# Layer 1 of a two-layer graph network: the sum of a tile's weights moved ahead of other work in three engines' order

## The chip, the core and the metric

The kernel runs on one core of a Trainium2 chip. The metric is the device time of one execution in microseconds (us). An execution is one program, in which TensorE (PE), VectorE (DVE), ScalarE (ACT), GpSimd (POOL) and SyncE (SP) each work through their own list of instructions in order, and meet at semaphores.

## What is computed

Two layers of graph attention over 3125 nodes of 1024 features, with 50,000 edges, each layer behind a layer norm and a ReLU and added to its input. The change lies in the second one, called layer 1:

```python
def _L1_gnn_ref(x, W, a, src, dst):
    h = x @ W
    a_l, a_r = (a[0, :d], a[0, d:])
    al = h @ a_l
    ar = h @ a_r
    e = jnp.exp(-jax.nn.leaky_relu(al[src] + ar[dst], negative_slope=0.1))
    rowsum = jax.ops.segment_sum(e, src, num_segments=N)
    h_prime = jax.ops.segment_sum(e[:, None] * h[dst], src, num_segments=N)
    h_prime = h_prime / (rowsum[:, None] + EPS)
    return jax.nn.elu(h_prime)
```

The kernel exchanges two linear steps: it takes the weighted mean of the rows of the layer's input first, and multiplies the mean by W after that.

## The kernel before

Layer 1 is the function `collect`, which runs after everything else. The nodes are cut into 25 tiles of 128 (`TILES`). A tile's edges are laid out in five rounds (`RC`): four of the tile's own (`OWN`), and a fifth for edges that don't fit there. For each round POOL issues gathers of the rows at the other ends of the edges (indirect DMAs of 128 rows, four to a round, two to the fifth), into a ring of five slots and two more for fifth rounds. A slot is free again when PE has used it (`ring_free`).

A tile u then goes through these steps:

- DVE `weigh(r)` makes the exponents of round r = 5u + c in three steps (L1795, L1798, L1800); at a tile's first round it also makes the masks (`outside`). ACT's `weigh(r)` takes the exponential (L1661).
- PE `add_round(u, c)` multiplies weights and gathered rows and adds up in PSUM (`acc`, L1713), 16 recorded matmuls in an own round.
- DVE `sum_weights(u)` adds the weights of the five rounds to `w_sum` (L1807). PE `add_weights(u)` sums that over the partitions with a matmul against ones (L1723, `total_done`). DVE `invert(u)` makes `total` and its inverse (L1814, L1815). ACT `average(u)` scales `acc` by it: the mean rows (L1667).
- PE `turn(u, k)` transposes the mean rows in two halves (L1731); ACT `keep_high` copies a half out (L1673), DVE `split` makes the rest that the copy rounds off (L1819).
- PE `multiply(u, chunks)` multiplies by W in three products per chunk (L1745 to L1747). ACT and DVE `finish(u)` make the ELU and add the input (L1680, L1682, L1827, L1830); SP stores the tile and loads the next tile's input.

The order is written out by hand. Each engine runs through the same list of steps (u, c), u the tile and c the round, and does at each step what falls due there, in the order of the lines. DVE and ACT weigh two rounds ahead of PE (`AHEAD` = 2): at step (u, c) they weigh round 5u + c + 2, so at step (u, 4) round 1 of tile u + 1, and at step (u+1, 0) its round 2. PE at step (u, 4) adds round 4 and runs `multiply(u-1, (0, 1, 2))`, at step (u+1, 0) it adds round 0 of tile u + 1 and runs `multiply(u-1, (3, 4, 5))`. As an engine's list is worked off in order, a wait in it holds all that stands behind.

`add_weights(u)` waits for `w_summed`; `invert(u)` for `total_done`; `average(u)` for `inv_done`; `sum_weights(u)` for the exponentials of tile u's five rounds (`weighed`); `turn(u, 0)` for the mean rows; `add_round` for its gathers and its exponentials.

Of the kernel before, what the change touches and what calls it, by code (L numbers as in the profile page):

```python
# [27 lines left out]
TILES = -(-N // P)  # L28
# [21 lines left out]
RC = 5  # L50
# [1461 lines left out]
def collect(nc, w1, table1, x1_d, al_d, ident, idx1, idx1_first, loc1, iota, out):  # L1512
    RING = 5
    LASTS = 2
    AHEAD = 2
    EVEN = TAIL // 16 * 16
    with ExitStack() as ctx:
# [62 lines left out]
        def place(t, c):  # L1580

            return (OWN * t + c) % RING if c < OWN else RING + t % LASTS

        def fetched(t, c):

            return ring[:, place(t, c), :, :] if c < OWN else ring_last[:, t % LASTS, :, :]
# [14 lines left out]
        for r in range(TILES * RC):  # L1601
            t, c = divmod(r, RC)
# [4 lines left out]
        def steps():  # L1607

            return [(u, c) for u in range(TILES + 2) for c in range(RC)]
# [46 lines left out]
        @block.scalar  # L1656
        def _(act):
            def weigh(r):
                t, c = divmod(r, RC)
                act.wait_ge(masked, r + 1)  # L1660
                act.activation(weight[t % 2][:, c, :], weight[t % 2][:, c, :], ACT.Exp).then_inc(weighed, 1)  # L1661

            def average(t):
                act.wait_ge(inv_done, t + 1)
                if t >= 1:
                    act.wait_ge(turned_done, 2 * t)
                act.activation(mean[:, :], acc[t % 2][:, :], ACT.Copy, scale=inv[:, :]).then_inc(mean_done, 1)  # L1667

            def keep_high(t, k):
                act.wait_ge(turned_done, 2 * t + k + 1)  # L1670
                if t >= 1:
                    act.wait_ge(projected, t)
                act.activation(hT_high[:, k * half:(k + 1) * half, :].rearrange("p k n -> p (k n)"), tp[:, :], ACT.Copy)\  # L1673
                    .then_inc(high_done, 1)

            def finish(t):
                act.wait_ge(projected, t + 1)
                if t >= 1:
                    act.wait_ge(above_done, t)
                act.activation(below[:, :], mm[:, :], ACT.Relu, scale=-1.0).then_inc(below_done, 1)  # L1680
                act.wait_ge(below_done, t + 1)
                act.activation(below[:, :], below[:, :], ACT.Exp, scale=-1.0).then_inc(e_done, 1)  # L1682

            for r in range(AHEAD):
                weigh(r)
            for u, c in steps():
                if RC * u + c + AHEAD < RC * TILES:
                    weigh(RC * u + c + AHEAD)
                if RC * u + c < KC:
                    k = RC * u + c  # L1690
                    act.wait_ge(w_in[k % len(landing)], 16 * (k // len(landing) + 1))
                    act.activation(w_high[:, k, :], landing[k % len(landing)][:, :], ACT.Copy).then_inc(w_rounded, 1)
                if c == 0 and 1 <= u <= TILES:
                    average(u - 1)
                if c == 2 and 1 <= u <= TILES:
                    keep_high(u - 1, 0)
                if c == 2 and 2 <= u:
                    finish(u - 2)
                if c == 3 and 1 <= u <= TILES:
                    keep_high(u - 1, 1)  # L1700

        @block.tensor
        def _(pe):
            def add_round(t, c):
                r = RC * t + c
                if c == 0 and t >= 2:
                    pe.wait_ge(mean_done, t - 1)
                pe.wait_ge(gathered[place(t, c)], landings[r])
                pe.wait_ge(weighed, r + 1)
                wide = WIN if c < OWN else PAIR  # L1710
                for f in range(2):
                    for q in range(P // wide):
                        last = pe.matmul(acc[t % 2][q * wide:(q + 1) * wide, f * HALF:(f + 1) * HALF],  # L1713
                                         weight[t % 2][:, c, q * wide:(q + 1) * wide],
                                         fetched(t, c)[:, q, f * HALF:(f + 1) * HALF],
                                         start=c == 0, stop=c == RC - 1, skip_group_check=True)
                last.then_inc(ring_free, 1)

            def add_weights(t):
                pe.wait_ge(w_summed, t + 1)  # L1720
                if t >= 1:
                    pe.wait_ge(inv_done, t)
                pe.matmul(sums[:, 0:1], w_sum[:, :], ones[:, :], start=True, stop=True).then_inc(total_done, 1)  # L1723

            def turn(t, k):
                pe.wait_ge(mean_done, t + 1)
                pe.wait_ge(high_done, 2 * t + k)
                pe.wait_ge(low_done, 2 * t + k)
                for n in range(half):
                    c = k * half + n  # L1730
                    last = pe.transpose(tp[:, n * P:(n + 1) * P], mean[:, c * P:(c + 1) * P], ident[:, :])  # L1731
                last.then_inc(turned_done, 1)

            def multiply(t, chunks):
                for c in chunks:
                    if c % half == 0:
                        pe.wait_ge(high_done, 2 * t + c // half + 1)
                        pe.wait_ge(low_done, 2 * t + c // half + 1)
                    if c == 0 and t >= 1:
                        pe.wait_ge(above_done, t)  # L1740
                    if t == 0:
                        pe.wait_ge(w_split, KC)
                    for f in range(2):
                        cols = slice(f * HALF, (f + 1) * HALF)
                        pe.matmul(mm[:, cols], hT_high[:, c, :], w_high[:, c, cols], start=c == 0, stop=False)  # L1745
                        pe.matmul(mm[:, cols], hT_high[:, c, :], w_low[:, c, cols], start=False, stop=False)  # L1746
                        last = pe.matmul(mm[:, cols], hT_low[:, c, :], w_high[:, c, cols],  # L1747
                                         start=False, stop=c == KC - 1)
                if chunks[-1] == KC - 1:
                    last.then_inc(projected, 1)  # L1750

            pe.wait_ge(ones_set, 1)
            for u, c in steps():
                if u < TILES:
                    add_round(u, c)
                if c == 0 and 1 <= u <= TILES:
                    add_weights(u - 1)
                if c == 0 and 2 <= u:
                    multiply(u - 2, (3, 4, 5))
                if c == 1 and 2 <= u:  # L1760
                    multiply(u - 2, (6, 7))
                if c == 2 and 1 <= u <= TILES:
                    turn(u - 1, 0)
                if c == 3 and 1 <= u <= TILES:
                    turn(u - 1, 1)
                if c == 4 and 1 <= u <= TILES:
                    multiply(u - 1, (0, 1, 2))

        @block.vector
        def _(dve):  # L1770
# [39 lines left out]
            def invert(t):  # L1810
                dve.wait_ge(total_done, t + 1)
                if t >= 1:
                    dve.wait_ge(mean_done, t)
                then(dve.tensor_scalar(total[:, :], sums[:, 0:1], SUM_EPS, None, ALU.add), total_math)  # L1814
                then(dve.reciprocal(inv[:, :], total[:, :]), inv_done)  # L1815
# [18 lines left out]
            for r in range(AHEAD):  # L1834
                weigh(r)
            for u, c in steps():
                if RC * u + c + AHEAD < RC * TILES:
                    weigh(RC * u + c + AHEAD)
                if c == RC - 1 and u < TILES:
                    sum_weights(u)  # L1840
                if c == 0 and 1 <= u <= TILES:
                    invert(u - 1)
                if RC * u + c < KC:
                    k = RC * u + c
                    dve.wait_ge(w_rounded, k + 1)
                    dve.tensor_tensor(w_low[:, k, :], landing[k % len(landing)][:, :], w_high[:, k, :].bitcast(F32),
                                      ALU.subtract).then_inc(w_split, 1)
                if c == 2 and 1 <= u <= TILES:
                    split(u - 1, 0)
                if c == 2 and 2 <= u:  # L1850
                    finish(u - 2)
                if c == 3 and 1 <= u <= TILES:
                    split(u - 1, 1)
# [1367 lines left out]
```

## Time and profile before

| what | value |
| --- | --- |
| median of three runs | 2006.49 us (1999.12 to 2011.79) |
| profiled execution | 2009.14 us |
| its span, first to last instruction | 2007.8 us |
| PE busy in the span | 1570.2 us (78%) |
| DVE busy | 1261.6 us (63%) |
| POOL busy | 1043.9 us (52%) |
| ACT busy | 449.5 us (22%) |
| first round of layer 1 on PE | at 1292.2 us |

Times below are counted from the start of the span. A row of a group of instructions has the line, the engine, the operation, out<-in, the shape and the count, then the busy time and the mean of one in ns, and behind the second bar the idle time of the engine just ahead of them with what ended it. Matmuls are pipelined and the ends of them are modelled. "issue" stands for waits that end with nothing that the profile shows.

### The profile page before, as it was taken

To read this page: it belongs to the slowest core of one execution; us is meant where nothing else is said; L and a number is where in the kernel's file an instruction comes from. 1 tells how busy PE (TensorE), PEld (TensorE's weight loads), DVE (VectorE), ACT (ScalarE), POOL (GpSimd) and SP (SyncE) were. 2 spreads that over 40 slices of the span, in tenths; PEclk is the share of its full clock that TensorE was granted. 3 is DMA by queue.
4 is the path that set the end of the run, shared out by engine and by line. 5 is a ranking of instruction groups with operands and counts; after the bars stand their busy time and mean duration, and the time that the engine had idled before them with its cause. 6 is when DMAs were issued, how large, how long until landed. Compare 5 with 4: busy or idle time off the path is not lost. (4 is left out here: it accounts for less than half of the span.)

```text
span 2007.8 us, 27577 instructions
## 1 busy us (share of the span) xinstructions
PE 1570.2 (78%) x10293; PEld 823.0 (41%) x10293; DVE 1261.6 (63%) x2895; ACT 449.5 (22%) x768; POOL 1043.9 (52%) x1060
## 2 busy tenths in 40 slices
PE   4896999897267687777677687168998989999896
PEld 2453544443034344334343344014444444454454
DVE  4999999997347677777777778343344433334442
ACT  3332333221002211221122122122122212212221
POOL 1121212212656677677777661476667777766640
PEclk9897999999577787787877888579999999999998
DMA  7322333221889999999999994699999999999961
GB/s 236 93 88 64 87 94 97 86 93 49 318 324 350 353 371 379 379 370 382 368 373 379 368 380 143 244 409 350 352 354 362 355 359 359 351 351 349 350 229 48
DMA packets 170578, 554.46 MB, mean 276 GB/s; under 512 B 32195, under 2 KB 37178, under 8 KB 170080
## 3 DMA queue, kind: packets, MB, share of 16 engines
q0 software_dynamic: 128128, 417.93, 56.5%
q1 hardware_dynamic: 38708, 121.44, 17.5%
q10 hardware_dynamic: 3600, 13.24, 1.8%
q8 instruction: 84, 1.38, 0.3%
q14 instruction: 58, 0.48, 0.1%
HBM read 547.51 MB, written 53.52 MB: 299 GB/s over the span
## 5 line engine op out<-in xcount | busy, mean ns | idle before, releaser
L1101 POOL DMA_INDIRECT ring<-layer_rows,idx x360 | 401.4, 1115 | 189.2 <-issue 88.7
L1651 POOL DMA_INDIRECT ring<-layer_rows,idx x360 | 372.5, 1035 | 180.5 <-issue 95.2
L587 PE MATMUL mm<-w_sb,hT 128*128 128x512 f32 x800 | 360.3, 604 | 0.0
L1231 PE MATMUL acc<-ring,weight 128*32 128x256 f32 (+1 forms) x3600 | 339.3, 479 | 17.2 <-DVE weight L1354 10.0
L1713 PE MATMUL acc<-ring,weight 128*32 128x512 f32 x1600 | 224.3, 624 | 49.2 <-issue 46.0
L587 PEld LDWEIGHTS mm<-w_sb,hT 128*128 128x128 f32 x800 | 152.4, 196 | 173.3 <-issue 173.3
L1231 PEld LDWEIGHTS acc<-ring,weight 128*32 128x32 f32 (+1 forms) x3600 | 153.4, 137 | 151.4 <-issue 107.8
L1819 DVE TENSOR_TENSOR hT_low<-tp_l,hT_high 128x512 fp32r<-128x512 f32 x50 | 34.6, 692 | 269.9 <-issue 194.8
L466 POOL CAST row_l<-asd 128x4 bf16<-128x4 f32 x25 | 4.8, 191 | 335.3 <-DVE asd L676 335.3
L1745 PE MATMUL mm_l<-w_high,hT_high 128*128 128x512 f32 x400 | 170.8, 427 | 4.2 <-issue 2.3
L1747 PE MATMUL mm_l<-w_high,hT_low 128*128 128x512 f32 x400 | 163.8, 410 | 3.0 <-issue 2.9
L1746 PE MATMUL mm_l<-w_low,hT_high 128*128 128x512 f32 x400 | 163.5, 409 | 2.1 <-issue 1.9
L1319 DVE TENSOR_REDUCE highest<-wide 128x4 f32<-128x512 f32 x125 | 84.9, 679 | 54.2 <-DMA edge_windows<-win 30.1
L1713 PEld LDWEIGHTS acc<-ring,weight 128*32 128x32 f32 x1600 | 49.9, 111 | 165.3 <-issue 162.7
L772 DVE TENSOR_TENSOR_SCAN running<-mine,nought 100x1792 f16<-100x1792 f16 x28 | 108.8, 3887 | 1.0
L1111 ACT ACTIVATE score_T<-turned 128x128 bf16<-128x128 f32 (+1 forms) x125 | 34.1, 273 | 326.4 <-DMA last_bc<-row_last_windows 167.8
L1745 PEld LDWEIGHTS mm_l<-w_high,hT_high 128*128 128x128 f32 x400 | 78.6, 196 | 61.9 <-issue 44.3
L1167 PE MATMUL turned<-ident,ring 128*12 128x128 bf16 x450 | 33.8, 235 | 89.2 <-ACT score_T L1111 31.7
L1376 DVE SCALAR_TENSOR_TENSOR own<-own,self_w,acc 128x256 f32<-128x256 f32 x96 | 46.2, 481 | 79.9 <-DMA own<-layer_rows 51.4
L1661 ACT ACTIVATE weight<-weight 128x128 f32<-128x128 f32 x125 | 38.6, 309 | 257.2 <-issue 147.7
L676 DVE CUSTOM_DVE_ANT_0 prod<-row_l,att_bc 128x256 f32<-128x256 f32 x200 | 84.8, 424 | 9.1 <-issue 2.2
L1747 PEld LDWEIGHTS mm_l<-w_high,hT_low 128*128 128x128 f32 x400 | 78.1, 195 | 24.2 <-issue 5.4
(273 smaller groups left out, 2350.0 us busy)
## 6 DMA issues: line engine op xcount, KB each, us to landing
layer_rows<-row_l ACTq DMA_DIRECT2D x25, 517.0 KB
layer_rows<-row_l SPq DMA_DIRECT2D x25, 514.0 KB
x<-xb SPq DMA_DIRECT2D x25, 512.0 KB
x1t<-x SPq DMA_DIRECT2D x25, 512.0 KB
xt<-in_x_dram SPq DMA_DIRECT2D x24, 512.0 KB
xb<-in_x_dram SPq DMA_DIRECT2D x24, 512.0 KB
own<-layer_rows SPq DMA_DIRECT2D x24, 512.0 KB
out_dram<-y SPq DMA_DIRECT2D x24, 512.0 KB
```

Of the source, the lines that this page charges most:

```text
L587: last = pe.matmul(mm[k][:, f * HALF:(f + 1) * HALF], hT[k][:, c, :], w_sb[:, c, f * HALF:(f + 1) * HALF], start=c == 0, stop=c == KC - 1)
L676: dve.tensor_tensor_reduce(out=prod[:, :], in0=row[k][:, h * C:(h + 1) * C], in1=att_bc[:, j, h * C:(h + 1) * C], scale=1.0, scalar=0.0, o ...
L772: then(dve.tensor_tensor_scan(running[:, :], mine[c % 2][:, :], nought[0:NWP, 0:1].to_broadcast([NWP, CW]), 0.0, ALU.add, ALU.max), scanned)
L1101: pool.indirect_dma_start(out=ring[:, t % 2, blocks(c), :][:, q, :], out_offset=None, in_=table0, in_offset=bass.IndirectOffsetOnAxis(ap=i ...
L1231: last = pe.matmul(acc[t % 2][k * n:(k + 1) * n, h, :], by[:, k, h, :], ring[:, t % 2, blocks(c), h * C:(h + 1) * C][:, k, :], start=c == ...
L1319: then(dve.tensor_reduce(highest[:, c, :], wide[r % 2][:, :, :], AX_X, ALU.max), maxed)
L1376: one = dve.scalar_tensor_tensor(out=own_of(t)[:, cols], in0=own_of(t)[:, cols], scalar=self_w[t % 2][:, h:h + 1], in1=acc[t % 2][:, h, :] ...
L1651: pool.indirect_dma_start(out=fetched(t, c)[:, q, :], out_offset=None, in_=table1, in_offset=bass.IndirectOffsetOnAxis(ap=idx, axis=0), bo ...
L1713: last = pe.matmul(acc[t % 2][q * wide:(q + 1) * wide, f * HALF:(f + 1) * HALF], weight[t % 2][:, c, q * wide:(q + 1) * wide], fetched(t, ...
L1745: pe.matmul(mm[:, cols], hT_high[:, c, :], w_high[:, c, cols], start=c == 0, stop=False)
L1746: pe.matmul(mm[:, cols], hT_high[:, c, :], w_low[:, c, cols], start=False, stop=False)
L1747: last = pe.matmul(mm[:, cols], hT_low[:, c, :], w_high[:, c, cols], start=False, stop=c == KC - 1)
```

## The change

It changes the order of calls at three places in `collect`, and nothing else.

- ACT: at a tile's first step, `average(u - 1)` comes ahead of `weigh` of the round two further on (and ahead of rounding a chunk of W, which falls in the first eight steps), instead of behind them.
- PE: `add_weights(u)` moves from step (u + 1, 0), behind `add_round(u + 1, 0)`, to the end of step (u, 4), ahead of that round and behind `multiply(u - 1, (0, 1, 2))`.
- DVE: `sum_weights(u)` at step (u, 4) and `invert(u - 1)` at step (u, 0) come ahead of `weigh` of the round two further on, instead of behind it.

```diff
@@ ACT
             for u, c in steps():
+                if c == 0 and 1 <= u <= TILES:
+                    average(u - 1)
                 if RC * u + c + AHEAD < RC * TILES:
                     weigh(RC * u + c + AHEAD)
                 if RC * u + c < KC:
                     k = RC * u + c
                     act.wait_ge(w_in[k % len(landing)], 16 * (k // len(landing) + 1))
                     act.activation(w_high[:, k, :], landing[k % len(landing)][:, :], ACT.Copy).then_inc(w_rounded, 1)
-                if c == 0 and 1 <= u <= TILES:
-                    average(u - 1)
@@ PE
                 if u < TILES:
                     add_round(u, c)
-                if c == 0 and 1 <= u <= TILES:
-                    add_weights(u - 1)
                 if c == 0 and 2 <= u:
                     multiply(u - 2, (3, 4, 5))
...
                 if c == 4 and 1 <= u <= TILES:
                     multiply(u - 1, (0, 1, 2))
+                if c == RC - 1 and u < TILES:
+                    add_weights(u)
@@ DVE
             for u, c in steps():
-                if RC * u + c + AHEAD < RC * TILES:
-                    weigh(RC * u + c + AHEAD)
                 if c == RC - 1 and u < TILES:
                     sum_weights(u)
                 if c == 0 and 1 <= u <= TILES:
                     invert(u - 1)
+                if RC * u + c + AHEAD < RC * TILES:
+                    weigh(RC * u + c + AHEAD)
```

## Rows read from the trace of the kernel before

**Rows 1.** Busy time by stretch: stretch, its length, busy us per engine, PEclk, DMA share, GB/s

```profile
1380.00:1960.00 580.00, 528.14 (x2825) 276.25 (x2823) 228.67 (x525) 122.36 (x217) 383.68 (x371) 0.96 0.94 342
```

**Rows 2.** Groups of instructions, 1380 to 1960 us: sums, transposes, gathers, first weighing step

```profile
L1651 POOL DMA_INDIRECT ring<-layer_rows,idx x328 | 339.7, 1036 | 165.0 <-issue 86.3 <-DMA ring<-layer_rows,idx_last 42.3 <-PE acc L1713 36.4
...
L1731 PE MATMUL tp_l<-ident,mean 128*128 128x128 f32 x168 | 28.0, 291 | 21.3 <-issue 17.2 <-ACT hT_high L1673 2.0 <-DVE hT_low L1819 1.8
...
L1795 DVE TENSOR_TENSOR weight<-neg_al,ring 128x128 f32<-128x128 f32 x88 | 25.3, 287 | 6.3 <-issue 3.4 <-DMA ring<-layer_rows,idx 1.6
...
L1723 PE MATMUL sums<-ones,w_sum 128*128 128x1 f32 x44 | 8.8, 265 | 12.5 <-issue 9.4 <-DVE w_sum L1807 3.0
```

**Rows 3.** The chain of waits in order of time: start us, us, piece

```profile
1385.78 1.23 DVE w_sum L1807
...
1947.76 1.29 DVE w_sum L1807
```

**Rows 4.** Timeline, tile 11: start us, us, engine, line, operation, count [idle before]

```profile
1621.98 0.69 DVE L1819 TENSOR_TENSOR hT_low<-tp_l,hT_high 128x512 fp32r<-128x512 f32 x1 [0.93 <-issue]
1622.59 0.28 DVE L1795 TENSOR_TENSOR weight<-neg_al,ring 128x128 f32<-128x128 f32 x1
1622.62 1.92 PE L1713 MATMUL acc<-ring,weight 128*32 128x512 f32 x16
1623.59 1.27 DVE L1807 TENSOR_REDUCE w_sum<-weight 128x128 f32<-128x640 f32 x1
1624.92 0.38 PE L1723 MATMUL sums<-ones,w_sum 128*128 128x1 f32 x2 [0.37 <-issue]
...
1632.29 0.16 DVE L1814 TENSOR_SCALAR total<-sums 128x1 f32<-128x1 f32 x1 [6.57 <-remote]
1632.68 1.11 ACT L1667 ACTIVATE mean<-acc,inv 128x1024 f32<-128x1024 f32 x1 [6.62 <-issue]
...
1637.24 1.92 PE L1713 MATMUL acc<-ring,weight 128*32 128x512 f32 x16
...
1639.09 0.66 PE L1731 MATMUL tp_l<-ident,mean 128*128 128x128 f32 x4
```

**Rows 5.** Waits from 1300 to 1980 us: engine, instruction <- releaser: total us, times, longest

```profile
DVE total L1814 <- remote: 45.3, 12, 6.7
...
DVE total L1814 <- PE sums L1723: 25.7, 9, 7.7
...
PE sums L1723 <- issue: 9.4, 8, 1.6
...
PE sums L1723 <- DVE w_sum L1807: 6.0, 7, 3.0
```

**Rows 6.** Timeline: sums or total of tiles 0, 2, 6 and 10

```profile
1325.07 0.38 PE L1723 MATMUL sums<-ones,w_sum 128*128 128x1 f32 x2 [3.04 <-DVE w_sum L1807]
...
1387.07 0.38 PE L1723 MATMUL sums<-ones,w_sum 128*128 128x1 f32 x2 [1.65 <-issue]
...
1389.66 0.16 DVE L1814 TENSOR_SCALAR total<-sums 128x1 f32<-128x1 f32 x1 [1.77 <-remote]
...
1496.02 0.38 PE L1723 MATMUL sums<-ones,w_sum 128*128 128x1 f32 x2
...
1601.76 0.38 PE L1723 MATMUL sums<-ones,w_sum 128*128 128x1 f32 x2 [0.58 <-DVE w_sum L1807]
...
1602.59 0.16 DVE L1814 TENSOR_SCALAR total<-sums 128x1 f32<-128x1 f32 x1
```

**Rows 7.** Busy time by stretch: behind two sums matmuls, and two whole tiles

```profile
1387.10:1391.10 4.00, 4.00 (x12) 3.21 (x13) 1.99 (x9) 1.36 (x3) 2.15 (x4) 0.58 0.96 371
...
1469.80:1473.80 4.00, 4.00 (x18) 3.31 (x19) 1.97 (x9) 1.33 (x3) 2.16 (x3) 1.00 0.96 309
...
1600.44:1623.59 23.15, 22.57 (x134) 12.35 (x130) 10.61 (x24) 5.72 (x10) 16.62 (x17) 1.00 0.98 358
1623.59:1653.66 30.07, 24.25 (x138) 12.10 (x134) 10.55 (x25) 5.61 (x11) 20.97 (x21) 1.00 0.98 363
```

## What the change was predicted to do

> **What bounds the kernel now.** I read the page first: after some 1290 us of work that the change doesn't touch, TensorE (PE) is the busiest engine to the end. Then busy time by stretch: from 1380 to 1960 us, where 22 of the 25 tiles of layer 1 run, PE is busy for 528 of 580 us at a granted clock of 0.96, the next engine, GpSimd (POOL), for 384 [rows 1]. So this stretch is worth the 52 us that PE idles in it, plus what lies beside PE and hands it work late.
>
> The groups of instructions tell where PE idles: 12.5 us ahead of the column sums (L1723), 21.3 us ahead of the transposes (L1731) [rows 2]. The chain of waits runs through the sum of weights (w_sum, L1807) in nine tiles; the first and the last of these pieces stand here [rows 3]. POOL, which issues the gathers, waits 42.3 us for transfers and 36.4 us for PE's rounds, and VectorE (DVE) idles only 6.3 us ahead of its 88 first weighing steps, which need those gathers [rows 2]. So the gathers come in time, and POOL does not set the pace.
>
> The timeline of tile 11 shows the loop closely [rows 4]. DVE splits the second half of tile 10 (L1819, from 1621.98), weighs round (12,1) (first step at 1622.59), then sums tile 11's weights (1623.59 to 1624.86). PE ends its multiply at the same time, runs round (12,0) from 1622.62 for 1.92 us, and then waits 0.37 us for w_sum ahead of the sums matmul at 1624.92. PE and DVE are nearly in balance here, DVE being late by 0.4 us. What follows the sums has slack: the inverse is used by the mean rows, and these were ready at 1632.68 + 1.11 = 1633.79, 5.3 us before the transposes took them at 1639.09.
>
> **The change, part by part.** Nothing is added or removed: the same instructions, transfers and semaphores, in another order on three engines. Nothing moves on POOL's and SP's queues.
>
> DVE, first move: w_sum(u) runs ahead of weighing (u+1,1) instead of behind it. A weighing is three steps, in tile 11 from 1622.59 to 1623.59, so w_sum is ready 1.00 us sooner.
>
> PE's move: the sums matmul runs ahead of round (u+1,0) instead of behind it. It is wanted 1.92 us sooner, the length of that round [rows 4]. The two don't match: what PE waits for comes 1.00 us earlier, and PE asks for it 1.92 us earlier. Wherever PE waits for w_sum now, it will wait 0.92 us longer; in tile 11 that is 1.3 us instead of 0.37. Behind the waiting sums matmul stands round (u+1,0), whose weights and rows are there, and behind it everything else of PE; POOL in turn gets that round's ring slot later, which the early gathers hide.
>
> This is paid again in every such tile, since the loop closes through PE: sums, rounds and multiplies, transposes, the work of DVE and ACT, split, w_sum, sums. Round (u+1,0) comes into the loop (+1.92) and one weighing leaves it (-1.00).
>
> How many tiles: PE idles ahead of the sums 15 times, 8 put down to issue and 7 to w_sum, 15.4 us together [rows 5]. One of them is tile 0 with 3.04 us [rows 6], at the head of the stage, outside the even stretch; I count nothing there. That leaves 14. In the others PE came to a finished w_sum, as in tile 6, where the sums started without idling [rows 6]; there the slack takes up some or all of the 0.92 us, and I count nothing. The last tile has no next round, and its order on PE stays. Sum: 14 x 0.92 = 12.9 us.
>
> DVE, second move: the inverse stands ahead of weighing (u+1,2), so a late total now holds back that weighing instead of (u+1,3). Totals are late: DVE waited 21 times, 71.0 us in all, up to 7.7 us [rows 5]. In tile 11 the total was seen at 1632.29, 7.4 us after its matmul had started. Then weighing (12,2) would start where (12,3) did, 0.39 us later, and end near 1633.7. ACT's move puts the mean rows, done at 1633.79, ahead of that round's exponential, a third of a weighing's time, so the weights are there at about 1634.1. PE took round (12,2) at 1637.24 [rows 4]: 3.1 us of cover, so it costs nothing. Once the cover is gone, each further us of lateness is a us on PE. Round (u+1,1), which PE needs first, is weighed ahead of the inverse.
>
> ACT's move brings the mean rows, with the total not late, about 1 us forward, and they have 5.3 us to spare: worth nothing. So the part that could help has slack, and the part that costs is on PE.
>
> Bounds of the sum: 0, if PE's longer wait comes out of the 21.3 us that it idles further on ahead of the transposes [rows 2]; and 23 x 0.92 = 21.2 us, if every tile with a next round pays. I take the 14, the waits that stand in the trace.
>
> Longer waits may have a second price. PE waited 1.65 us ahead of the sums in tile 2 [rows 6], and in the next 4 us the granted clock was 0.58, a mixture of the full level (2.4 GHz) and the half one (1.2 GHz): 12 matmuls ran, where after the sums of tile 5, at 1.00, 18 did [rows 7]. Six matmuls of 4.00 / 18 = 0.22 us are 1.3 us. The bounds are 0 and 14 x 1.3 = 18.2 us. I take 0, as most tiles look like those behind which the clock stayed at 1.00, and keep the other end for the range. The Trainium skill, TensorE: Matmul & The Clock Gate, section "HAM oscillation — how this bites in real kernels", describes waits that let PE's clock fall, so that the work behind them starts at half rate; this speaks against the change. By that rule the time would come out as in the third rival below; the trace agrees in tile 2 and not in tile 5.
>
> **The rivals.** First, no change: PE's loss comes out of idle time that it has later in the tile. For it: from w_sum of tile 10 to that of 11 are 23.15 us with PE busy 22.57, from there to that of 12 are 30.07 with PE busy 24.25 [rows 7], so at least the long kind of tile has idle time to give. Against it: that idle time is a wait for work that itself starts behind the delayed sums. Price 0: 2006.5 us.
>
> Second, faster. In tile 10 PE had idled 0.58 us ahead of the sums, and DVE had the total 0.8 us after; in tile 11 PE had idled 0.37 us, and it came after 7.4 us [rows 4, 6]; the stretch after the first was short, after the second long. If what PE has finished becomes visible sooner behind an idle PE, the new wait of 1.3 us shortens long tiles by 6.9 us each. The 22 tiles take 580 / 22 = 26.4 us on average, as if ten were long. With half of them, 5 x 6.9 = 34.5 us gained less 12.9 is a gain of 21.6: 1984.9 us. Against it: in tile 2, behind 1.65 us of idle PE, the total still came 2.6 us after [rows 6]. That the change brings inverse and mean forward, as it does by its order, gives nothing beyond this.
>
> Third, slower by more: the clock falls behind the longer waits. If all 14 cost 1.3 us, this is 12.9 + 18.2 = 31.1: 2037.6 us. It decides from six falls on: 12.9 + 6 x 1.3 = 20.7 us, over 1%. For it and against it: tiles 2 and 5 as above.
>
> **How the numbers follow.** The profiled execution took 2009.14 us, its span 2007.8. With the sum, 2009.1 + 12.9 = 2022.0. The median of the three runs, 2006.49, lies 2.65 us lower, so in terms of runs it is 2019.4; I write 2019. The three runs lie between 1999 and 2012, so about 1% (20 us) is what a measurement of this kernel can tell from no change. Chances: forecast 0.40 (own range 2008 to 2030), no change 0.23, faster 0.20, slower by more 0.17. Faster by over 1% (under 1986.4) is three quarters of the second rival, five tiles or more: 0.15. Slower by over 1% (over 2026.6) is the third rival and 0.09 of the forecast, for the bound of 21.2 us: 0.26. The rest, 0.59, is within 1%. The range 1982 to 2040 reaches just past the prices of the second and the third rival and leaves out about 0.1 on either side.
>
> **What would show it.** Right: between 1380 and 1960 us PE's idle time ahead of the sums grows from 12.5 to about 25 us, a round whose weights are ready starts late behind it, w_sum follows the split directly, and the sums matmuls of tiles 10 and 11, 23.16 us apart now [rows 4, 6], come to lie about 24.1 apart. The inverse comes sooner after w_sum, the transposes don't. No change: less idle time ahead of the transposes, by as much. The second rival: no more tiles of 30 us, and DVE's 71 us ahead of L1814 shrink. The third: a granted clock well under 0.96 in the same stretch. I am wrong outright if PE waits for weighing (u+1,2), or if w_sum finds its own tile's exponentials unfinished.

## The result, and the profile after

The changed kernel takes 2019.65 us in the median against 2006.83 us for the kernel before in runs on the same chips: ratio 1.0065, 95% interval 1.005 to 1.008, so 12.8 us slower. The profiled execution took 2021.11 us, its span 2019.5 us.

Busy time by stretch, changed kernel, the row that answers to [rows 1] (stretch, length, busy us of PE, PEld, DVE, ACT, POOL, then PEclk, DMA share, GB/s):

```profile
1380.00:1960.00 580.00, 520.94 (x2752) 264.02 (x2748) 225.69 (x513) 120.46 (x212) 377.67 (x372) 0.94 0.95 344
```

The groups of instructions of the same stretch, to be read against [rows 2]:

```profile
L1651 POOL DMA_INDIRECT ring<-layer_rows,idx x329 | 330.3, 1004 | 183.2 <-issue 78.5 <-PE acc L1713 74.6 <-DMA ring<-layer_rows,idx_last 30.2
...
L1731 PE MATMUL tp_l<-ident,mean 128*128 128x128 f32 x168 | 27.5, 287 | 9.1 <-issue 5.7 <-DVE hT_low L1819 3.5
...
L1723 PE MATMUL sums<-ones,w_sum 128*128 128x1 f32 x42 | 9.4, 294 | 41.5 <-issue 31.4 <-DVE w_sum L1807 10.0
L1814 DVE TENSOR_SCALAR total<-sums 128x1 f32<-128x1 f32 x21 | 3.3, 158 | 12.9 <-remote 12.2
```

PE's idle time ahead of the sums grew from 12.5 to 41.5 us, far more than the 25 us that were forecast. Ahead of the transposes it fell from 21.3 to 9.1 us, and DVE's wait for the total nearly went.

Tiles 2 to 23 make it exact: from one w_sum to the other the kernel before needs 561.98 us [rows 3], the changed one, from 1386.65 to 1959.01 us, 572.36 us, for 2726 and 2730 recorded matmuls. The stretch and two groups of PE, first before, then after:

```profile
1385.78:1947.76 561.98, 510.81 (x2726) 266.40 (x2730) 221.30 (x505) 119.20 (x211) 380.06 (x368) 0.96 0.96 349
...
L1713 PE MATMUL acc<-ring,weight 128*32 128x512 f32 x1340 | 177.7, 603 | 10.6 <-issue 10.2
L1745 PE MATMUL mm_l<-w_high,hT_high 128*128 128x512 f32 x336 | 143.5, 427 | 2.3 <-issue 2.3
```

```profile
1386.65:1959.01 572.36, 515.75 (x2730) 260.71 (x2730) 220.63 (x506) 119.55 (x210) 373.41 (x368) 0.94 0.95 343
...
L1713 PE MATMUL acc<-ring,weight 128*32 128x512 f32 x1344 | 193.2, 677 | 2.4 <-issue 2.3
L1745 PE MATMUL mm_l<-w_high,hT_high 128*128 128x512 f32 x336 | 140.2, 417 | 0.9 <-issue 0.9
```

Of the 10.4 us, 4.9 are longer busy time and 5.4 more idle time. Behind both stand larger terms of both signs: the own rounds (L1713) are busy 15.5 us longer, the multiplies shorter; the wait ahead of the sums grew by some 29 us, that ahead of transposes and rounds shrank by some 20.

One tile of the changed kernel, 12 to 13, from its timeline (start us, us, engine, line, operation, count [idle before]):

```profile
1660.29 1.22 DVE L1807 TENSOR_REDUCE w_sum<-weight 128x128 f32<-128x640 f32 x1
...
1661.57 0.42 PE L1723 MATMUL sums<-ones,w_sum 128*128 128x1 f32 x2 [2.07 <-issue]
1661.91 3.53 PE L1713 MATMUL acc<-ring,weight 128*32 128x512 f32 x16
...
1662.42 0.16 DVE L1814 TENSOR_SCALAR total<-sums 128x1 f32<-128x1 f32 x1
...
1676.49 0.66 PE L1731 MATMUL tp_l<-ident,mean 128*128 128x128 f32 x4
...
1677.70 0.60 ACT L1673 ACTIVATE hT_high<-tp_l 128x512 fp32r<-128x512 f32 x1 [11.64 <-PE tp_l L1731]
...
1679.24 0.63 PE L1731 MATMUL tp_l<-ident,mean 128*128 128x128 f32 x4 [0.23 <-DVE hT_low L1819]
...
1683.99 0.99 POOL L1651 DMA_INDIRECT ring_last<-layer_rows,idx  x1 [0.30 <-issue]
...
1684.76 0.31 ACT L1661 ACTIVATE weight<-weight 128x128 f32<-128x128 f32 x1 [4.46 <-issue]
...
1686.37 0.60 ACT L1673 ACTIVATE hT_high<-tp_l 128x512 fp32r<-128x512 f32 x1 [1.30 <-DMA ring<-layer_rows]
1686.55 0.99 POOL L1651 DMA_INDIRECT ring<-layer_rows,idx  x1 [1.57 <-DMA ring<-layer_rows,idx_last]
1687.07 0.69 DVE L1819 TENSOR_TENSOR hT_low<-tp_l,hT_high 128x512 fp32r<-128x512 f32 x1 [2.34 <-issue]
1687.68 1.22 DVE L1807 TENSOR_REDUCE w_sum<-weight 128x128 f32<-128x640 f32 x1
...
1688.95 0.49 PE L1723 MATMUL sums<-ones,w_sum 128*128 128x1 f32 x2 [2.29 <-DVE w_sum L1807]
1689.37 3.45 PE L1713 MATMUL acc<-ring,weight 128*32 128x512 f32 x16
```

The loop closes in 27.38 us from sums to sums. Three pieces make it: PE's own work from the sums to the end of the second transposes, 1661.57 to 1679.87 us (18.30 us, with a round of 3.53 us in place of 1.92); 6.50 us until ACT's copy of these transposes starts at 1686.37; and copy, split and w_sum, 2.58 us. Most of the 6.50 us is order: ACT's list has an exponential of the next tile ahead of this copy, which waits for DVE and ends at 1685.07. From then on ACT is free, and the remaining 1.30 us are lateness: the transposes have ended on PE, by the profile's modelled end, and ACT does not yet go on. The copy starts 1.4 us after POOL, which had issued ten gathers without a break, stopped at 1684.98. PE is through its multiply at 1686.66, so it waits 2.29 us for w_sum, and the round behind the wait runs slowly. The stretch behind the first sums above shows the clock, 0.59 granted, a mixture of 2.4 and 1.2 GHz:

```profile
1661.95:1665.95 4.00, 4.00 (x20) 1.04 (x20) 3.36 (x13) 2.14 (x5) 1.97 (x3) 0.59 0.92 322
```

This pattern, with the 6.5 us and 1.25 to 1.36 us of free ACT in them, stands in 15 of the 22 tiles; in the kernel before, short and long tiles alternate [rows 7].

### The profile page after: what moved, and what is told of

Read it like the earlier page. It is cut to its first block and busy times, and to the rows that moved or that the text cites. A ratio compares the mean times of both kernels' runs of the same rounds, so it can differ in the third digit from the quotient of the medians.

```text
span 2019.5 us, 27600 instructions
## 1 busy us (share of the span) xinstructions
PE 1573.3 (78%) x10293; PEld 817.4 (40%) x10293; DVE 1260.4 (62%) x2895; ACT 449.8 (22%) x768; POOL 1033.9 (51%) x1060
## 5 line engine op out<-in xcount | busy, mean ns | idle before, releaser
L1101 POOL DMA_INDIRECT ring<-layer_rows,idx x360 | 399.4, 1110 | 192.7 <-issue 88.4
L1651 POOL DMA_INDIRECT ring<-layer_rows,idx x360 | 361.9, 1005 | 198.4 <-issue 86.7
L1713 PE MATMUL acc<-ring,weight 128*32 128x512 f32 x1600 | 236.9, 688 | 39.4 <-ACT weight L1661 24.3
L1745 PE MATMUL mm_l<-w_high,hT_high 128*128 128x512 f32 x400 | 166.7, 417 | 4.3 <-issue 2.5
L1747 PE MATMUL mm_l<-w_high,hT_low 128*128 128x512 f32 x400 | 159.1, 398 | 3.3 <-issue 3.3
L1746 PE MATMUL mm_l<-w_low,hT_high 128*128 128x512 f32 x400 | 158.6, 397 | 1.9 <-issue 1.9
L1713 PEld LDWEIGHTS acc<-ring,weight 128*32 128x32 f32 x1600 | 47.5, 118 | 149.7 <-issue 149.4
L1376 DVE SCALAR_TENSOR_TENSOR own<-own,self_w,acc 128x256 f32<-128x256 f32 x96 | 46.2, 481 | 78.7 <-DMA own<-layer_rows 54.3
L1673 ACT ACTIVATE hT_high<-tp_l 128x512 fp32r<-128x512 f32 x50 | 29.7, 594 | 282.6 <-PE tp_l L1731 233.3
```

Source lines behind the costliest of these rows:

```text
L1101: pool.indirect_dma_start(out=ring[:, t % 2, blocks(c), :][:, q, :], out_offset=None, in_=table0, in_offset=bass.IndirectOffsetOnAxis(ap=i ...
L1376: one = dve.scalar_tensor_tensor(out=own_of(t)[:, cols], in0=own_of(t)[:, cols], scalar=self_w[t % 2][:, h:h + 1], in1=acc[t % 2][:, h, :] ...
L1651: pool.indirect_dma_start(out=fetched(t, c)[:, q, :], out_offset=None, in_=table1, in_offset=bass.IndirectOffsetOnAxis(ap=idx, axis=0), bo ...
```

## The experiments

The first theory is that of the prediction: PE's loop through w_sum sets the tile, so each us of wait ahead of the sums is paid or gained. The rival theory: something beside PE, POOL's gathers with what hangs on them, keeps the kernel before at its pace, and a change on PE and DVE counts only beyond that.

All runs in one table. "Ahead of sums" and "ahead of transposes" are PE's idle us in the groups between 1380 and 1960 us, PEclk that of the same stretch; "tile" is the distance of w_sum from tile 2 to tile 23 by 21. Ratios are to the kernel before on the same chip; it took 2007.8 and 2008.5 us beside runs 1 to 8, 2000.55 beside 9 to 11 and 2008.07 us beside 12. The last four columns come from one profiled execution each; it took 2000.06 us in run 2, 2016.73 us in run 6 and 1994.15 us in run 11, some way from these medians.

| kernel | median us | ratio (95%) | ahead of sums | ahead of transposes | PEclk | tile us |
| --- | --- | --- | --- | --- | --- | --- |
| before | 2006.83 | 1 | 12.5 | 21.3 | 0.96 | 26.76 |
| after | 2019.65 | 1.0065 (1.005 to 1.008) | 41.5 | 9.1 | 0.94 | 27.26 |
| 1: PE's move alone | 2052.96 | 1.0216 (1.0175 to 1.0257) | 65.6 | 5.2 | 0.91 | 28.78 |
| 2: DVE's moves alone | 2007.46 | 0.9993 (0.997 to 1.0016) | 3.3 | 27.6 | 0.98 | 26.58 |
| 3: after, w_sum ahead of the split | 2003.49 | 0.9966 (0.9939 to 0.9994) | 0.0 | 46.2 | 0.96 | 26.57 |
| 4: before, w_sum ahead of the split | 2008.72 | 0.9994 (0.9965 to 1.0022) | 0.9 | 29.8 | 0.96 | 26.70 |
| 5: after, inverse and mean as before | 2020.39 | 1.0057 (1.0031 to 1.0082) | 43.4 | 8.7 | 0.94 | 27.35 |
| 6: after, narrow rows | 2010.44 | 1.0005 (0.9982 to 1.0029) | 38.1 | 18.4 | 0.95 | 27.22 |
| 7: after, half the gathers | 1943.46 | 0.9685 (0.9639 to 0.973) | 24.3 | 1.6 | 0.99 | 23.83 |
| 8: before, half the gathers | 1922.46 | 0.9568 (0.9526 to 0.9609) | 7.5 | 1.6 | 0.99 | 22.92 |
| 9: after, POOL waits once a tile | 1996.84 | 0.9991 (0.9961 to 1.0021) | 24.9 | 12.7 | 0.99 | 26.46 |
| 10: run 3, POOL waits once a tile | 1993.09 | 0.9966 (0.9949 to 0.9983) | 0.0 | 41.7 | 0.96 | 26.45 |
| 11: after, POOL pauses once a tile | 2003.65 | 1.0012 (0.9978 to 1.0046) | 26.2 | 11.7 | 0.99 | 26.73 |
| 12: before, POOL waits once a tile | 2004.95 | 0.9982 (0.9956 to 1.0007) | 7.5 | 26.6 | 0.98 | 26.59 |

**1. PE's move alone.** Only PE's part of the change is made.

```diff
-                if c == 0 and 1 <= u <= TILES:
-                    add_weights(u - 1)
...
+                if c == RC - 1 and u < TILES:
+                    add_weights(u)
```

> Only PE's part of the change: the sums matmul ahead of round (u+1,0); DVE and ACT keep the old order, so the sum of weights (w_sum) still stands behind weighing (u+1,1). Theory 1, PE waits for w_sum: it is asked for 1.92 us earlier and comes no earlier, so 1.00 us more per tile is lost than with the whole change, 22 tiles, about 2041 us, and PE idles about 65 us ahead of the sums between 1380 and 1960 us (42.6 with the whole change). Theory 2, how late PE's finished work is seen decides and the sums' place on PE sets that, not w_sum's: about as with the whole change, 2020 us.

The groups of this kernel, sums:

```profile
L1723 PE MATMUL sums<-ones,w_sum 128*128 128x1 f32 x40 | 9.7, 312 | 65.6 <-issue 50.3 <-DVE w_sum L1807 8.2 <-ACT weight L1661 7.1
```

The wait came out as expected; the time is 12 us above the first theory's. All 20 rounds behind the sums took 3.2 to 3.6 us here, where 1.92 us is the length at the full clock: 32.7 us of added busy time, which the expectation did not count.

**2. DVE's moves alone.** DVE's part of the diff, with PE and ACT as before.

```diff
-                if RC * u + c + AHEAD < RC * TILES:
-                    weigh(RC * u + c + AHEAD)
                 if c == RC - 1 and u < TILES:
                     sum_weights(u)
                 if c == 0 and 1 <= u <= TILES:
                     invert(u - 1)
+                if RC * u + c + AHEAD < RC * TILES:
+                    weigh(RC * u + c + AHEAD)
```

> Only DVE's part: w_sum ahead of weighing (u+1,1), the inverse ahead of weighing (u+1,2); PE and ACT keep the old order. Theory 1: w_sum comes 1.00 us earlier and is asked for when it was, so most of the 12.5 us that PE idled ahead of the sums before the change goes, 8 to 10 us gained, about 1998 us. Theory 2: the late totals and the change of long and short tiles stay, as the sums still go out behind a round, and nothing is gained: 2007 us or a little more.

Groups of this kernel:

```profile
L1731 PE MATMUL tp_l<-ident,mean 128*128 128x128 f32 x176 | 29.1, 289 | 27.6 <-issue 26.6 <-DVE hT_low L1819 0.5
L1723 PE MATMUL sums<-ones,w_sum 128*128 128x1 f32 x44 | 8.7, 257 | 3.3 <-issue 2.6 <-DVE w_sum L1807 0.7
L1814 DVE TENSOR_SCALAR total<-sums 128x1 f32<-128x1 f32 x22 | 3.5, 158 | 84.3 <-remote 52.9 <-PE sums L1723 29.2 <-issue 2.1
```

The wait ahead of the sums fell from 12.5 to 3.3 us and the time stayed: PE idles ahead of the transposes instead, and the totals are seen later. In the kernel before, that wait wasn't on the path that sets the pace.

**3 and 4. The sum of weights ahead of the split.** w_sum doesn't need the split, only the exponentials. Run 3 is the changed kernel with w_sum moved ahead of `split(u - 1, 1)`; run 4 is the kernel before with this one move.

```diff
-                if c == RC - 1 and u < TILES:
-                    sum_weights(u)
...
+                if c == 3 and u < TILES:
+                    sum_weights(u)
                 if c == 3 and 1 <= u <= TILES:
                     split(u - 1, 1)
```

> The whole change, and w_sum moved further ahead, to step (u,3) in front of the second split, which waits for the transposes to be seen. Theory 1: w_sum is ready before PE asks for it, so the 42.6 us that PE idles ahead of the sums go and nothing takes their place: about 1977 us or less, as the clock stays up too. Theory 2: what PE waited for was only the messenger of its own late semaphores, and the wait comes back at the multiplies or transposes: at least 2005 us.

> The kernel before, with one edit: w_sum at step (u,3), in front of the second split. PE, ACT and the inverse keep the old order. Theory 1: PE no longer waits for w_sum, the 12.5 us go, about 1994 us, and the tiles still change between short and long. Theory 2: the same time as before, 2007 us, as the late totals and transposes set it.

In run 3 the wait ahead of the sums is 0.0 us, the change's loss is gone, and the kernel is 0.3% faster than before, no more. Its groups show where the rest stays:

```profile
L1731 PE MATMUL tp_l<-ident,mean 128*128 128x128 f32 x176 | 31.4, 305 | 46.2 <-issue 32.3 <-DVE hT_low L1819 13.9
L1723 PE MATMUL sums<-ones,w_sum 128*128 128x1 f32 x44 | 6.7, 221 | 0.0
```

PE's idle time only changed place, and a tile takes 26.57 us, as in run 2. Run 4 removes the wait from the kernel before and gains nothing. The gain hoped for in run 3 (at most 1977 us) is missed by 26 us.

**5. The inverse and the mean rows as before.** The changed kernel with `invert` and `average` back behind the weighing; only w_sum and the sums are moved.

```diff
@@ ACT
-                if c == 0 and 1 <= u <= TILES:
-                    average(u - 1)
...
+                if c == 0 and 1 <= u <= TILES:
+                    average(u - 1)
@@ DVE
-                if c == 0 and 1 <= u <= TILES:
-                    invert(u - 1)
                 if RC * u + c + AHEAD < RC * TILES:
                     weigh(RC * u + c + AHEAD)
+                if c == 0 and 1 <= u <= TILES:
+                    invert(u - 1)
```

> The whole change without its two moves of the inverse and the mean rows: DVE inverts and ACT makes the mean rows behind weighing (u+1,2), as before; w_sum and the sums matmul stay moved. Theory 1, the price is what PE waits ahead of the sums and the moves of inverse and mean are worth nothing: 2020 us, tiles of 27.4 us. Rival, the early inverse is what made the totals prompt and the tiles even: tiles change between short and long again, DVE waits some 64 us for totals, and the time moves by 10 us or more.

2020.39 against 2019.65 us: these moves are worth nothing that can be measured. The whole loss comes with the sums.

**6. Narrow rows.** Each gathered row brings 64 of its 1028 columns; the number of gathers stays.

```diff
-                        out=fetched(t, c)[:, q, :], out_offset=None, in_=table1,
+                        out=fetched(t, c)[:, q, :] if t < 2 else fetched(t, c)[:, q, 0:64], out_offset=None,
+                        in_=table1 if t < 2 else table1.rearrange("n r -> (n r)").rearrange("(m k) -> m k", k=64),
```

> The whole change, but from the third tile on each gather fetches 64 numbers of a row instead of 1028, so the results are not the layer's; POOL issues as many gathers with as many rows. The second transposes are seen 6.5 us late in the changed kernel. Theory 1, this lateness comes with POOL's issuing of gathers: tiles stay at 27 us, 2020 us or a little less. Theory 2, it comes with the bytes that the gathers move: the transposes are seen at once, tiles of 24 to 25 us, about 1960 us.

The stretch of this kernel:

```profile
1380.00:1960.00 580.00, 518.47 (x2777) 268.30 (x2776) 226.85 (x521) 122.42 (x217) 381.16 (x371) 0.95 0.23 61
```

61 instead of 344 GB/s, and a tile still takes 27.22 us with 38.1 us of idle PE ahead of the sums. Tiles of 24 to 25 us, which the second theory wanted, did not come, so most of the pattern doesn't hang on the bytes. A part may: the ratio, 1.0005, lies below the changed kernel's 1.0065. The profile can't settle that. Its execution, at 2016.73 us, was only 4.4 us faster than the changed kernel's, and w_sum of tile 2 already came 4.8 us earlier; from there to tile 23 it gained only 0.8 us.

**7 and 8. Half the gathers, after and before.** From tile 2 on, each round issues half of its gathers; PE's work stays.

```diff
+        def issued(t, c):
+            cols = columns(t, c)
+            return cols if t < 2 else cols[:(len(cols) + 1) // 2]
...
-                for q, w in enumerate(columns(t, c)):
+                for q, w in enumerate(issued(t, c)):
```

> The whole change with half of the gathers left out from the third tile on (two of four in an own round, one of two in a fifth), so the results are not the layer's; PE, DVE and ACT do all their work. Theory 1 (order on PE): without late semaphores the loop shows bare, 23.15 us a tile with the old order and 24.1 with the new: about 2020 - 22 x 3.3 = 1947 us here, and some 20 us more than with the same edit of the kernel before. Theory 2 (the order costs only together with the late semaphores): no more than 5 us above that one.

> The kernel before with the same half of the gathers left out. If the 26.6 us per tile of the kernel before are set by POOL's gathers, or by PE's finished work being seen late while POOL issues them, the tiles fall to about 23 us: 2007 - 22 x 3.5 = 1930 us. If PE with DVE's chain sets them, they stay near 26.6 and the time near 2007 us.

Stretch and sums of run 7 (after), 1380 to 1880 us, and a second half's transposes with their copy:

```profile
1380.00:1880.00 500.00, 475.70 (x2733) 253.95 (x2730) 220.64 (x503) 117.51 (x211) 183.95 (x183) 1.00 0.70 219
...
L1728 PE MATMUL sums<-ones,w_sum 128*128 128x1 f32 x42 | 8.0, 260 | 24.3 <-DVE w_sum L1812 24.3
...
1607.94 0.66 PE L1736 MATMUL tp_l<-ident,mean 128*128 128x128 f32 x4
...
1613.26 0.31 ACT L1666 ACTIVATE weight<-weight 128x128 f32<-128x128 f32 x1 [4.46 <-DVE weight L1805]
...
1613.47 0.58 ACT L1678 ACTIVATE hT_high<-tp_l 128x512 fp32r<-128x512 f32 x1
```

and of run 8 (before), with the copy of a first half:

```profile
1380.00:1880.00 500.00, 492.57 (x2836) 262.58 (x2837) 228.47 (x521) 122.81 (x218) 185.86 (x183) 1.00 0.70 220
...
L1728 PE MATMUL sums<-ones,w_sum 128*128 128x1 f32 x44 | 8.4, 260 | 7.5 <-DVE w_sum L1812 7.5
...
1620.63 0.66 PE L1736 MATMUL tp_l<-ident,mean 128*128 128x128 f32 x4
...
1621.32 0.60 ACT L1678 ACTIVATE hT_high<-tp_l 128x512 fp32r<-128x512 f32 x1 [8.54 <-PE tp_l L1736]
```

Here the prediction's balance stands bare. Every tile is alike, PE is the bound, and the clock is 1.00. PE waits 7.5 / 22 = 0.34 us per tile before and 24.3 / 21 = 1.16 us after; the tiles are 22.92 and 23.83 us long, 0.91 us apart. The medians are 21.0 us apart: paid in every tile, the order costs about the 21.2 us of the prediction's upper bound. The kernels are 76 and 86 us faster than with all gathers (each beside its own full version), so gathers do set the pace. And nothing is seen late. The copy of a first half starts 0.03 us after its transposes end (1621.29), in all 23 waits for them in either run. The copy of a second half, in run 7, starts 4.87 us after its transposes (1608.60 to 1613.47), but ACT never idles for it: the exponential ahead of it in ACT's list ends only then. So of the 6.5 us in the changed kernel with all gathers, 4.87 belong to the order of ACT and DVE, and about 1.6 us come with the gathers.

**9 to 12. A stop of POOL's gathers.** Runs 9, 10 and 12 let POOL wait, ahead of a tile's fifth round, for the transposes of the tile two before; run 11 puts four small memsets there.

```diff
+                if c == OWN and t >= 2:
+                    pool.wait_ge(turned_done, 2 * t - 2)
                 for q, w in enumerate(columns(t, c)):
```

```diff
...
+                if c == OWN and t >= 2:
+                    for k in range(4):
+                        pool.memset(rest[:, :], 0.0).then_inc(rested, 1)
+                        pool.wait_ge(rested, 4 * (t - 2) + k + 1)
                 for q, w in enumerate(columns(t, c)):
```

> The changed kernel; POOL, ahead of the two gathers of tile t's fifth round, waits for the transposes of tile t-2. In tile 13 these ended on PE at 1679.9 us, POOL reached the fifth round's gathers at 1682.4, and ACT's copy, which waits for the transposes, started at 1686.4, when POOL had stopped for a ring slot. Theory 1 (what PE has finished is seen late while POOL issues gathers back to back, and soon after POOL stops): POOL waits some 1.3 us, the copy starts near 1683.7, about 2.7 us sooner; the split, the sum of weights and the sums matmul follow it, so the 41.5 us of idle PE ahead of the sums between 1380 and 1960 us fall under 10, and the time goes to 1990 to 2008 (POOL's own floor of about 26.6 us per tile stays or grows by the pause). Theory 2 (the lateness is PE's own: seen only when the multiply behind the transposes has drained): POOL waits about 4 us in every tile, until the copy starts, ring slots fill later, and the time is 2020 or more.

> The version with the sum of weights ahead of the split (2003.5 us), and POOL's wait for the transposes of tile t-2 ahead of tile t's fifth round. There PE idles 46 us ahead of the transposes between 1380 and 1960 us and 0 ahead of the sums. Theory 1 (finished work of PE is seen soon after POOL stops): the copy and the split of the second half come sooner, PE's multiply behind them isn't late, idle time ahead of the transposes shrinks, and the time is 1985 to 2003. Theory 2 (PE's own lateness, or POOL's gathers alone set the pace): the pause comes on top of 18 gathers of 1.30 us, up to 1.3 us x 22 tiles, 2003 to 2032.

> The changed kernel; POOL, ahead of tile t's fifth round, runs four small memsets of 128x128 and waits for each, so it stops issuing gathers for roughly 1 us without waiting for PE. Theory 1 (a stop of POOL's gathers lets PE's finished work be seen): as with the wait for the transposes, under 2012. Theory 2: the pause only costs, 2020 to 2040. If theory 1 holds with the wait and not here, it is the wait on a semaphore and not the break in gathers that counts.

> The kernel before with POOL's wait for the transposes of tile t-2 ahead of tile t's fifth round, which took the changed kernel from 1.0065 to 0.999 of before. Theory 1 (before already stands at POOL's floor of some 26.4 us per tile, the wait only takes away what the change had added beyond it): within 0.4% of before. Theory 2 (the wait is worth some 13 us in any order, so the change still costs 13 us beside it): 0.993 of before.

Run 9 takes away the changed kernel's loss, as the first theory of its expectation had it, but the wait ahead of the sums fell to 24.9 us and not under 10. That expectation had the copy start 2.7 us sooner, when ACT could gain only the 1.30 us in which it was free. What is left of the wait is the order's own: 24.9 us in run 9 and 26.2 us in run 11 stand beside the 24.3 us of run 7 and the 25 us of the prediction. Run 11 does the same without waiting for PE (1.0012), so the break in the gathers counts and not the semaphore. In both the clock is back at 0.99. Run 12 leaves the kernel before where it was, and run 10 stands at run 3's ratio: the stop isn't worth anything of its own. It brings the changed kernel back to the pace of the kernel before, and below that pace lies nothing that these orders reach. Runs 3 and 10 are 0.3% faster than the kernel before.

Run 11 shows what a break does, around two tiles:

```profile
1573.95 0.66 PE L1737 MATMUL tp_l<-ident,mean 128*128 128x128 f32 x4
...
1574.64 0.60 ACT L1679 ACTIVATE hT_high<-tp_l 128x512 fp32r<-128x512 f32 x1 [8.52 <-PE tp_l L1737]
...
1587.18 0.99 POOL L1657 DMA_INDIRECT ring<-layer_rows,idx  x1 [0.31 <-issue]
...
1597.77 0.66 PE L1737 MATMUL tp_l<-ident,mean 128*128 128x128 f32 x4
1598.36 1.46 PE L1719 MATMUL acc<-ring,weight 128*32 128x512 f32 x5
...
1600.90 1.06 PE L1719 MATMUL acc<-ring,weight 128*32 128x512 f32 x3 [1.08 <-issue]
1601.45 0.99 POOL L1657 DMA_INDIRECT ring<-layer_rows,idx  x1 [0.30 <-issue]
1602.32 1.77 PE L1719 MATMUL acc<-ring,weight 128*32 128x512 f32 x4 [0.37 <-issue]
1604.45 1.07 PE L1719 MATMUL acc<-ring,weight 128*32 128x512 f32 x4 [0.36 <-issue]
1604.65 0.60 ACT L1679 ACTIVATE hT_high<-tp_l 128x512 fp32r<-128x512 f32 x1 [11.56 <-DMA xb<-in_x_dram]
1604.83 0.99 POOL L1657 DMA_INDIRECT ring<-layer_rows,idx  x1 [2.39 <-DMA ring<-layer_rows,idx_last]
```

Soon after a break, the copy follows its transposes by 0.03 us (1574.61 to 1574.64). Behind gathers without a break (the first and the last before the stop stand above), transposes that ended at 1598.43 are copied 6.2 us later, 2.2 us after POOL stopped at 1602.44. In run 11 these two cases alternate, and tiles of 24 and 30 us with them. PE itself is held up in the late case: its round behind these transposes comes in four pieces, over 7.16 us in place of 1.92. All eight first-half copies that come over 6 us late in run 11 have such a round of 7.0 to 7.2 us behind their transposes; behind the other 14 it takes 1.92 or 1.93 us, one of them 4.4 us late all the same. But in run 9 a stop isn't always needed:

```profile
1677.67 1.05 POOL L1653 DMA_INDIRECT ring<-layer_rows,idx  x1 [1.84 <-DMA ring<-layer_rows,idx_last]
...
1684.06 0.66 PE L1733 MATMUL tp_l<-ident,mean 128*128 128x128 f32 x4
...
1689.15 0.60 ACT L1675 ACTIVATE hT_high<-tp_l 128x512 fp32r<-128x512 f32 x1 [10.63 <-DMA ring<-layer_rows]
...
1695.69 1.03 POOL L1653 DMA_INDIRECT ring_last<-layer_rows,idx  x1 [2.69 <-PE acc L1715]
```

POOL issued from 1677.67 to 1692.99 us without a break, and the copy came 4.4 us late within that. So a break often ends the lateness, but not only a break does.

## Why the prediction was right, and where its steps were not

The time, 2019.65 us against 2019 predicted, came out, and so did the sign and the place (PE's wait for w_sum). But the sum that led there is not what happened.

- **Price of the two moves, 0.92 us a tile:** right. With half the gathers, where nothing covers it, a tile is 0.91 us longer and PE's wait 0.82 us.
- **"POOL does not set the pace":** wrong, and this step carries the rest. Half the gathers are worth 76 and 86 us. Runs 2 and 4 remove most of the wait that 14 tiles were charged for and gain nothing. I read the 6.3 us ahead of the weighing as proof that gathers are no limit. They act elsewhere: on PE's own rounds, and on the time from PE's end of a step until another engine goes on.
- **"14 waiting tiles x 0.92 = 12.9 us":** mis-sized on both sides. PE's wait ahead of the sums grew by 29 us and not by 12.9. Some 17 us of that are the order alone, paid in every tile (7.5 us in run 8, 24.3 us in run 7). The rest is about what ACT idles longer for the second half's transposes, 21.1 us in place of 10.3, as the split and w_sum follow that copy. (Of the 14 waits counted, one, 0.26 us at 1791.69, lies between the two matmuls of one sum, which leaves 13 tiles.) Against it, the first rival's absorption happened: 12.2 us less idling ahead of the transposes, 8.2 us less ahead of the own rounds. Net, tiles 2 to 23 lost 10.4 us.
- **Clock: "I take 0":** wrong as a step. Of the 21 rounds behind the sums between 1380 and 1960 us, 15 took 3.2 to 3.6 us and not 1.92, together 22 us of added busy time. The third rival's 18.2 us was close to that, but its net price is small, since the other rounds and the multiplies take less than before: over the same matmuls PE is busy only 4.9 us longer. The Trainium skill, TensorE: Matmul & The Clock Gate, section "HAM oscillation — how this bites in real kernels", describes waits that let PE's clock fall, so that the work behind them starts at half rate. These 15 rounds agree; in run 7, behind waits of 1.16 us, none of 21 did so, and in run 11, with waits of at most 1.41 us, none took over 2.42 us.
- **The second rival:** half of it happened. 19 of 21 totals follow the end of their sums by less than 0.5 us, DVE's wait for them fell from 71.0 us [rows 5] to 12.2 us in the same view (the last tile's 1.8 us come after it), and the tiles of 30 us went, but for two. No time was gained, and the part of the lateness that lies in the loop through w_sum grew. Counted as the time in which the later engine idled behind PE's modelled end, 1380 to 1960 us, DVE's for the totals fell from 48.1 to 12.9 us and ACT's for first halves from 28.0 to 14.9 us, while ACT's for second halves rose from 10.3 to 21.1 us.
- **Inverse and mean rows worth nothing:** right (run 5).
- **"The sums of tiles 10 and 11 come to lie about 24.1 us apart":** not so; the tiles even out at 27.4 us, between the short and the long kind of before.

What the runs show together: eight kernels with all gathers, the one before among them, take 26.4 to 26.8 us a tile, wherever PE idles. The changed order makes a loop of 27.4 us: the 23.8 us that it has in run 7, 1.6 us of late copy, 1.6 us of a round at the lower clock, and some 0.3 us more on PE. It exceeds that pace by 0.5 us a tile on average. Breaking one link brings it back: w_sum ahead of the split (run 3), or a break in the gathers, with which ACT idles 1.1 us in place of 21.1 for the second halves (runs 9 and 11). The lateness as a whole doesn't go: in run 11 ACT idles 57.4 us for first halves, in run 9 DVE 57.7 us for totals. The agreement with 12.9 us is luck as far as these runs show. How the 26.5 us divide between POOL's issuing (18 gathers of 1.30 us are 23.4 us, and POOL also waits some 3.6 us a tile ahead of them [rows 2]), PE's rounds in pieces and the lateness stays open: half the gathers take away all of them.

## What to carry to other kernels

A wait that stands in the trace is worth its length only if its engine paces the stretch; take it away in a trial order (runs 2 and 4) before pricing what makes it longer. Moving a consumer further ahead than its producer costs the difference in every turn of a loop, and the wait can cost again in the clock behind it. When finished work is seen us late, write down end and start for each pair, and when the later engine became free: only the time in which it stood idle is lateness, the rest is the order of its own list.

## What was not expected of the hardware

While POOL issued gathers back to back in the changed kernel, between 1380 and 1960 us DVE stood idle for up to 6.9 us and ACT for up to 2.9 us behind the modelled end of what they waited for from PE; in run 11 ACT did so for 6.2 us. PE itself is slowed in the same stretches. Its own rounds, 1392 recorded matmuls in the kernel before (1380 to 1960 us) and in run 8 (1380 to 1880 us):

```profile
L1713 PE MATMUL acc<-ring,weight 128*32 128x512 f32 x1392 | 184.2, 603 | 10.6 <-issue 10.2
```

```profile
L1718 PE MATMUL acc<-ring,weight 128*32 128x512 f32 x1392 | 167.4, 598 | 0.0
```

With all gathers they cost 16.8 us more of busy time and 10.6 us of idle time, while one matmul is hardly longer: they come in pieces. The two late totals of the changed kernel (idle 5.4 and 6.9 us) go with rounds of 6.5 and 9.0 us, as the late copies of run 11 do with theirs.

The Trainium skill, Perfetto Trace Analysis, section "Tensor Engine Instruction (MATMUL, LD_WEIGHTS)", says that PE's end in a profile is an estimate, so the lateness could be a fault of the modelled ends. With half the gathers the same modelled ends are followed after 0.03 us by every copy that ACT waits for, so the model fits an undisturbed PE. Where PE runs in pieces, the records can't tell whether the transposes ended late or were seen late. The lateness stays when the gathers bring 61 instead of 344 GB/s (run 6), and a break in the gathers often ends it (run 11). What holds PE up, and why it ends without a break at times (run 9), stays open.
